# Experts' silu by tanh, exponentials first in ScalarE's step, and three layer norms applied by ScalarE

**Profiler page.** How to read it: one execution, slowest core, us unless ns; L and a number is a source line. 1 busy time by engine, 2 the same in 40 slices (tenths; PEclk the granted TensorE clock), 3 DMA queues, 4 the chain that set the end, 5 groups by cost and what they waited for, 6 DMA issues and landing times. The chain is left out here.

```text
span 1177.2 us, 14533 instructions
## 1 busy us (share of the span) xinstructions
PE 861.5 (73%) x4024; PEld 563.0 (48%) x4024; DVE 799.6 (68%) x1741; ACT 637.7 (54%) x1007; POOL 710.9 (60%) x619
## 2 busy tenths in 40 slices
PE   4286786855788998778789977668868798725364
PEld 2032332421346766534557653345767788513254
DVE  5478979886867867677877787995635554656501
ACT  1467374572388889549668864244625364313331
POOL 3697878769866557987847587756106631443133
PEclk9698797986889999888889988678979799756577
DMA  9545434336434666745446555332666465100020
GB/s 283 113 123 127 125 105 123 98 98 178 115 112 119 202 185 192 214 119 149 118 137 177 150 172 184 94 94 81 203 203 200 135 173 168 54 24 12 20 69 27
DMA packets 135377, 155.26 MB, mean 132 GB/s; under 512 B 16070, under 2 KB 85823, under 8 KB 135169
## 3 DMA queue, kind: packets, MB, share of 16 engines
q1 hardware_dynamic: 128208, 138.83, 41.5%
q0 software_dynamic: 7088, 15.51, 4.1%
HBM read 134.35 MB, written 23.25 MB: 134 GB/s over the span
## 5 line engine op out<-in xcount | busy, mean ns | idle before, releaser
L559 POOL TENSOR_TENSOR ring<-chan,ring 128x512 f32<-128x512 f32 x256 | 322.8, 1279 | 167.8 <-DVE ps L1178 89.6
L917 PE MATMUL ps<-ring,consts_s 128*128 128x512 f32 x512 | 299.2, 716 | 83.1 <-POOL ring L567 82.9
L668 ACT ACT_TABLE_LOAD x175 | 224.5, 1283 | 57.4 <-PE ps L957 16.6
L707 ACT ACTIVATE ps<-chan,neg_a 128x512 f32<-128x512 f32 x256 | 175.7, 690 | 135.0 <-DVE ring L1186 66.4
L939 PE MATMUL ps<-xgT,w_s 128*112 128x128 f32 x1104 | 202.8, 310 | 49.1 <-DVE act_s L1305 25.4
L917 PEld LDWEIGHTS ps<-ring,consts_s 128*128 128x128 f32 x512 | 108.6, 228 | 214.3 <-POOL ring L567 110.7
L939 PEld LDWEIGHTS ps<-xgT,w_s 128*112 128x112 f32 x1104 | 168.1, 191 | 73.6 <-issue 31.5
L567 POOL TENSOR_TENSOR ring<-ring 128x512 f32<-128x512 f32 x128 | 164.7, 1287 | 0.4
L940 PE MATMUL ps<-sel,bias_s 72*112 72x128 bf16 x552 | 127.7, 231 | 0.0
L1178 DVE TENSOR_TENSOR_SCAN ring<-ps,carry,ring 128x512 f32<-128x512 f32 x64 | 81.9, 1280 | 65.1 <-ACT ps L707 35.9
L1178 DVE TENSOR_TENSOR_SCAN ring<-ps,ring 128x512 f32<-128x512 f32 x64 | 78.0, 1218 | 47.0 <-ACT ps L707 37.3
(11 more groups left out here) (231 smaller groups left out, 1187.5 us busy)
## 6 DMA issues: line engine op xcount, KB each, us to landing
ring<-bc_scratch SPq DMA_DIRECT2D x128, 512.0 KB, 5.7
w_s<-in_w SPq DMA_DIRECT2D x92, 336.0 KB, 3.8
w_s<-in_w SPq DMA_DIRECT2D x92, 168.0 KB, 4.6
xg<-token_scratch SPq DMA_DIRECT2D x20, 256.0 KB, 5.6
expert_scratch<-yo SPq DMA_DIRECT2D x20, 256.0 KB, 5.8
dispatch_scratch<-ring POOLq DMA_DIRECT2D x1, 2064.0 KB, 10.7
chan<-dispatch_scratch SPq DMA_DIRECT2D x8, 258.0 KB, 2.8
res<-in_x SPq DMA_DIRECT2D x8, 256.0 KB, 13.3
```

The lines of the kernel that those rows point to most:

```text
L559: G.tensor_tensor(bx[:, g % UR, :], dtu[:, b % 2, h, :], bc[:, m % BCR, 0, :], ALU.mult)\
L668: S.preload_act_table_set(which)
L707: S.activation(dA[:, h, :], dt[:, b % 2, h, :], ACT.Exp, scale=neg_a[:, h, n:n + 1])\
L917: mm(yacc[:, h, :], ident, hc[:, (b * N + n) % CR, h, :], start=False, stop=(n == N - 1)).then_inc(acc_done, 1)
```

**Old kernel.**

- time, median of 3 runs: 1176.18 us (1174.64 to 1179.65)
- the profiled execution: time, span: 1178.96 us, 1177.2 us
- TensorE matmul busy: 861.5 us, 73%
- VectorE busy: 799.6 us, 68%
- GpSimd busy: 710.9 us, 60%
- ScalarE busy: 637.7 us, 54%
- VectorE applying the norms of input, ffn and attention (21.8 + 10.0 + 13.0): 44.8 us

**Computes.**

```python
x = x + mamba(layernorm(x))      # causal convolution, silu, 16 states per channel, gate silu(z)
x = x + experts(layernorm(x))    # 8 experts, top 2, softmax of the two logits
x = x + attention(layernorm(x))  # linear attention with decay, sigmoid gate
x = x + moe(layernorm(x))        # 8 experts, top 1, capacity 256, gelu

# mamba:   dt = softplus(...); dA = exp(dt * A[n]); h = dA * h + dt * B[n] * u; y += C[n] * h
# experts: a, g = split(x @ W1[e] + b1[e]); out += cw[e] * ((a * silu(g)) @ W2[e] + b2[e])
def layernorm(x, eps=1e-5):
    return (x - mean(x)) / sqrt(var(x) + eps)
```

**Patch.**

- The experts' silu(g) becomes tanh(g/2) on ScalarE, and VectorE computes ((tanh + 1) * g) and then (that * 0.5) * a, in two operations per tile in place of one. The PSUM bank of g is released by VectorE's first operation, not by ScalarE.
- Exp and tanh accept a set that holds both. ln still asks for the set of logarithms (which also serves exp), and the silu of the input stage for the set of silu (which also serves tanh).
- ScalarE's step begins with the saving of the scan's state, then the exponential of the second half, then that of the first half of the next step. Before, the two exponentials of a step stood apart, with input, routing and expert work between them.
- The norms of input, ffn and attention are applied by ScalarE as scale*x + shift. VectorE makes the shift, -mean*rstd, in one more small operation. The norm of the last block stays on VectorE.

```diff
-        LOG_EXP, SILU_TANH = "natural_log_exp_and_others", "silu_and_others"
+        LOG_EXP, EXP_TANH, SILU_TANH = "natural_log_exp_and_others", "exp_and_others", "silu_and_others"
+        EXP, TANH = (EXP_TANH, LOG_EXP), (EXP_TANH, SILU_TANH)
...
-            def tables(which):
-
-                if holds != [which]:
-                    S.preload_act_table_set(which)
-                    holds[:] = [which]
+            def tables(first, *others):
+
+                if not holds or holds[0] not in (first, *others):
+                    S.preload_act_table_set(first)
+                    holds[:] = [first]
...
+            def norm_apply(name, b, dst, scale, bias):
+                for j in range(NT):
+                    last = S.activation(dst(j), res[:, b, j, :], ACT.Identity, scale=scale[:, j:j + 1],
+                                        bias=bias[:, j:j + 1])
+                last.then_inc(xn_ready[name], 1)
...
-                tables(LOG_EXP)
+                tables(*EXP)
                 S.activation(dA[:, h, :], dt[:, b % 2, h, :], ACT.Exp, scale=neg_a[:, h, n:n + 1])\
                     .then_inc(exp_ready, 1)
...
+                if k == 2:
+                    act.wait_ge(shift_ready["in"], 1 if b == 0 else 2)
+                    if b:
+                        act.wait_ge(b_stored, 16 * b)
+                        after_read(act, "in.dt1", b - 1)
+                    norm_apply("in", b, lambda j: xn_a[:, j, :], rstd_in[:, b, :], shift_in[:, b, :])
...
+                if k == 5:
+                    i = b // PARTS
+                    act.wait_ge(shift_ready["ffn"], b + 1)
+                    if i and first_part(b):
+                        act.wait_ge(xs_scattered[(i - 1) % 2], ((i - 1) // 2 + 1) * PARTS * 2 * NT * 16)
+                    norm_apply("ffn", b, lambda j: xn_f[:, b % PARTS, j, :], rstd["ffn"], shift["ffn"])
...
-                    tables(SILU_TANH)
-                    S.activation(sg[:, j % 2, :], gate, ACT.Silu).then_inc(silu_ready, 1)
+                    tables(*TANH)
+                    S.activation(sg[:, j % 2, :], gate, ACT.Tanh, scale=0.5).then_inc(tanh_ready, 1)
...
+                if k == 3:
+                    act.wait_ge(shift_ready["attn"], b + 1)
+                    if b:
+                        after_read(act, "attn.T", b - 1)
+                    norm_apply("attn", b, lambda j: x2n[:, j, :], rstd["attn"], shift["attn"])
...
             for t in range(STEPS):
+                for b, k in parts_at(t, 1):
+                    if 0 <= k < N:
+                        keep_state(b, k)
                 for b, k in parts_at(t, 0):
+                    if 0 <= k < N:
+                        decays(b, k, 1)
+                for b, k in parts_at(t, -1):
                     if 0 <= k < N:
                         decays(b, k, 0)
...
-                for b, k in parts_at(t, 1):
-                    if 0 <= k < N:
-                        keep_state(b, k)
-                for b, k in parts_at(t, 0):
-                    if 0 <= k < N:
-                        decays(b, k, 1)
...
-                for part, bank, free, made in ((1, gate, silu_ready, gate_done), (0, up, act_ready, gu_done)):
+                for part, bank, free, made in ((1, gate, gate_read, gate_done), (0, up, act_ready, gu_done)):
...
+                V.scalar_tensor_tensor(out=shift[name][:, :], in0=mv[name][:, :, 0], scalar=-1.0, in1=rstd[name][:, :],
+                                       op0=ALU.mult, op1=ALU.mult).then_inc(shift_ready[name], 1)
...
-                    dve.wait_ge(silu_ready, j + 1)
-                    dve.wait_ge(gu_done, j + 1)
+                    dve.wait_ge(tanh_ready, j + 1)
                     if j >= AR:
                         wait_outputs_of(dve, j - AR)
-                    V.tensor_tensor(act_s[:, j % AR, :], up, sg[:, j % 2, :], ALU.mult).then_inc(act_ready, 1)
+                    V.scalar_tensor_tensor(out=act_s[:, j % AR, :], in0=sg[:, j % 2, :], scalar=1.0, in1=gate,
+                                           op0=ALU.add, op1=ALU.mult).then_inc(gate_read, 1)
+                    dve.wait_ge(gate_read, j + 1)
+                    dve.wait_ge(gu_done, j + 1)
+                    V.scalar_tensor_tensor(out=act_s[:, j % AR, :], in0=act_s[:, j % AR, :], scalar=0.5, in1=up,
+                                           op0=ALU.mult, op1=ALU.mult).then_inc(act_ready, 1)
```

More of the change, by code:

```diff
@@ L185, in build_program @@
         var2, r0_2, rt_2, rstd_2 = (sb(f"{what}_moe", [P, 2, NT]) for what in ("var", "r0", "rt", "rstd"))
+        shift = {n: sb(f"shift_{n}", [P, NT]) for n in ("ffn", "attn")}
+        shift_in = sb("shift_in", [P, NB, NT])
         eps_s = sb("eps_s", [P, 1])
@@ L243, in build_program @@
         rstd_ready = {n: sem(f"rstd_ready_{n}") for n in LN}
+        shift_ready = {n: sem(f"shift_ready_{n}") for n in LN if n != "moe"}
         xn_ready = {n: sem(f"xn_ready_{n}") for n in LN}
@@ L270, in build_program @@
         gu_done = sem("gate_up_done")
-        silu_ready = sem("silu_ready")
+        tanh_ready = sem("tanh_ready")
+        gate_read = sem("gate_read")
         act_ready = sem("act_ready")
@@ L786, in experts, with experts_tanh @@
                             .then_inc(has_read(f"o{g}", i), 1)
-            def experts_silu(i, k):
+            def experts_tanh(i, k):
                 if k in TILE_AT:
@@ L868, in _ @@
                 for i, k in batches_at(t, D_E):
-                    experts_silu(i, k)
+                    experts_tanh(i, k)
                 for b, k in parts_at(t, D_C):
@@ L1131, in newton_of_inputs @@
                 refine(r0_in[:, parts, :], rt_in[:, parts, :], mv_in[:, parts, :, 1], EPS, rstd_in[:, parts, :])
+                V.scalar_tensor_tensor(out=shift_in[:, parts, :], in0=mv_in[:, parts, :, 0], scalar=-1.0,
+                                       in1=rstd_in[:, parts, :], op0=ALU.mult, op1=ALU.mult)\
+                    .then_inc(shift_ready["in"], 1)
             def stats_into(to, name, b):
@@ L1195, in inputs @@
                 if k == 2:
[L1196 to L1199, removed]
                     if first_part(b):
@@ L1226, in route @@
                     newton("ffn", b)
-                    if i and first_part(b):
-                        dve.wait_ge(xs_scattered[(i - 1) % 2], ((i - 1) // 2 + 1) * PARTS * 2 * NT * 16)
-                    norm_apply("ffn", b, lambda j: xn_f[:, part, j, :], mv["ffn"], rstd["ffn"])
                 if k == 8:
@@ L1326, in attention @@
                     newton("attn", b)
-                    if b:
-                        after_read(dve, "attn.T", b - 1)
-                    norm_apply("attn", b, lambda j: x2n[:, j, :], mv["attn"], rstd["attn"])
                 before_k = 0.0 if first_part(b) else carry_kv[:, 0:1]
```

**Forecast.** Where experts run beside the scan, TensorE was taken as nearly full and ScalarE as the other limit. Winning 18 us of TensorE's idle time and 20 us of scan waits gave 38 us less, 1138 us, range 1100 to 1170.

**Outcome.** Run time went up by 1.5%.

The changed kernel takes 1196.86 us (median of 4, 1193.83 to 1198.85) beside 1177.91 us for the kernel before (median of 4): ratio 1.0148, 95% interval 1.0112 to 1.0185, clear of noise. The ratios here are estimates on record, each with its interval; they need not equal the quotient of the two medians, which is 1.0161 for this pair. The profiled execution took 1193.83 us, its span 1191.8 us.

The account below looks back on a forecast made before the run.

Parts of the forecast that it names:

- exponentials first takes away a quarter of the scans' waits, 20 us: Scan, 240 to 960 us: exponentials first in ScalarE's step saves 20 of the 80.5 us that VectorE's scans wait.
- About 70 loads go, 90 us of ScalarE: Expert tiles beside the scan: tanh ends silu's table swapping, about 70 of 175 loads go, 90 us of ScalarE.
- The sum: Whole kernel: 18 us from TensorE's idle time plus 20 us from exponentials first, tail nothing; 38 us less, 1138 us.
- the two stretches: About 360 to 480 and 600 to 720 us, experts during the scan; TensorE idles 10 and 13 us, 18 counted won.
- VectorE ends even, ScalarE some 44 us lighter: Whole kernel: VectorE gives up 44.8 us of norms, gains 51 us; ScalarE loses 90 us of loads, gains 46 us.
- The strongest way to slower: Gate bank freed by VectorE, ScalarE waiting early for the scan: TensorE's 25.4 us product wait doubles, 1202 us; slower 0.10.

**Why the prediction was wrong.**

The forecast was 38 us less; the median came out 19 us more, 1196.86 us beside 1177.91.

**Main cause: the order of ScalarE's step.** With the former order put back and all else as changed, the kernel took 1170.27 us beside 1180.4 us for the kernel before (ratio 0.9911), where the whole change has 1.0148: the order costs about 2.4%. Of the three parts of the change it is the only one whose undoing alone made the kernel faster than before. Exponentials first means that ScalarE, which works in program order, waits at the head of each step for VectorE's product of the step before and then for VectorE's scan of this step, and only then turns to the evictions, norms and tanh that TensorE and VectorE wait for. Of the 2.4%, moving just the exponential of the next step's first half behind the tanh gave 1.3 back (1.0148 to 1.0013); the rest lies with the state and the second half's exponential standing ahead of the step's other work.

**The step that failed: "exponentials first takes away a quarter of the scans' waits, 20 us".** It took away more of the wait than that: in the part of the scan in which expert tiles run (its steps 57 to 128 of 128) VectorE waited 78.2 us for exponentials before and 17.8 us after. But it was counted as time, and the price was left out: in that part VectorE's wait for the tanh of its tiles is 52.4 us, where the silu cost it 8.4. Against the kernel with tanh and norms in the former order, the two waits together grew from 46.6 to 70.2 us, and that part of the scan is 22 us longer (499.1 and 476.7 us). The part ahead of it is 10 us longer (329.1 and 319.1), and the part behind the scan 6 us shorter (363.6 and 369.6).

**Two parts of the change cure the same wait.** The tanh removes table loads ahead of exponentials, the order puts exponentials ahead of the rest. With tanh and norms in the former order the wait for exponentials in the part with experts is already down to 37.2 us, so the order could take only 19 more, and it added 43 us of waiting for the tanh. In the kernel with silu and the norms on VectorE the order took 55 us of that wait, which other waits of VectorE used up: its idle time in that part stayed at 113 us. There the order costs only 0.4% (1186.45 us beside 1180.4). The lengths of the stages, each from one execution, fit this. In the part with experts the order costs 4 us with the silu and 22 to 23 with the tanh, wherever the norms stand. In the part ahead of the tiles it costs 10 us with the norms on ScalarE, and 0 to 4 with them on VectorE.

**"About 70 loads go, 90 us of ScalarE": right, but no time came of it.** 71 went. The sum took 18 us for it, out of the 23 us in which TensorE idled in the two stretches; TensorE's idle time there is 10.6 and 16.7 us after, so none was won, and this term of the sum failed as well. With the tanh alone (former order, norms on VectorE) the kernel took 1182.52 us beside 1179.34 (ratio 1.0075): no faster, and by its interval a little slower. With silu put back in the changed kernel it took 1187.61 us beside 1180.4 (ratio 1.0055, and 1.0148 with the tanh), although 87 loads came back. With the tanh alone the part of the scan with experts is 9 us shorter: VectorE lost 45 us of waiting for exponentials, but got 23 us more work on balance, the second product of its tiles above all, and other waits took another 13. The part ahead of the experts is 6 us longer; 29 table loads stand there instead of 26, since a logarithm now finds the set of exp and tanh in place, and VectorE waits 29.6 us for exponentials there, 22.9 before. The part behind the scan is 7 us longer, and why stays open: VectorE's wait for the tanh of its tiles is 56.6 us there, but before the change it waited 70.6 for silu and matmuls together. Nor was it tried apart what the second product, the sets and the later release of the bank each cost.

**"VectorE ends even, ScalarE some 44 us lighter": nearly right.** VectorE is 809.5 us busy beside 799.6; the second product took 50.9 us, the norms gave back 44.8. ScalarE is 55 us lighter: one identity takes 479 ns for an expected 484, but four in a row take 1.63 us because they overlap, so that the 96 took 39 us and not 46. The norms on ScalarE bring about 1.6% in the former order (ratios 1.0075 without them, 0.9911 with), or 1.1% by the medians. In the new order it is 0.5% (1.0195 and 1.0148), which the intervals do not separate from nothing. The norms on ScalarE were not run by themselves, with the silu and the former order. The difference fits the cause, since in the new order they too stand behind the wait for the scan. The Trainium skill, "ScalarE: Activation LUTs", section "What ACT_TABLE_LOAD costs", gives 186 ns + 0.833 ns per element and 93 ns for each operand that is a column; for 128 elements and two columns that is an estimate of 479 ns, and the trace agrees.

**The strongest way to slower came in part.** It named ScalarE's early wait for the scan, late evictions and TensorE's wait for VectorE's product, and the early wait is what came. It had a chance of 0.10, and the early wait was given no size. Its 1202 us, near the measured 1196.86, is in part luck: it was reckoned from a doubling of TensorE's wait for the product. That wait rose from 25.4 to 42.9 us between 240 and 960 us, but that is not what the order does: in the part of the scan with experts it is 31.9 us in the changed kernel and 29.5 us with the former order.

**What to carry to other kernels.**

On an engine that works in program order, an instruction moved forward takes its own wait with it, and all that it overtakes then waits as well: before moving it, read what releases it, and list who waits for the work behind it. Two changes that cure the same wait do not add; size the second on the trace of the first. A table load saved is worth at most what the engine behind it idles for, less what the substitute function costs on the next engine.

**What the runs showed of the hardware.**

A change of table set costs the load and hardly more. ScalarE in the kernel before:

```profile
405.22 0.69 ACT L707 ACTIVATE ps<-chan,neg_a 128x512 f32<-128x512 f32 x1
405.93 1.28 ACT L668 ACT_TABLE_LOAD   x1
407.22 0.49 ACT L795 ACTIVATE sg<-ps 112x384 f32<-112x384 f32 x1
```

The load begins 0.02 us after the exponential has ended, and the silu 0.01 us after the load: 1.3 us in all. Of the 175 loads of this trace, 141 begin within 0.05 us of the end of ScalarE's instruction before, and behind none does ScalarE idle for more than 0.24 us. The Trainium skill, "ScalarE: Activation LUTs", section "What ACT_TABLE_LOAD costs", has the same 1283 ns for the load but adds about 1380 ns of drain for each switch; this trace shows no such drain, and the measurement decides.

A late norm cost TensorE more than its wait: slower matmuls followed. In the changed kernel TensorE did nothing from 147.9 to 151.3 us, and then the convolution ran at a granted clock of 0.50, the lower level of 1.2 GHz; in the kernel before it was at work in that stretch, and its convolution had 1.00, 2.4 GHz. First the changed kernel, then the one before (length; busy time of TensorE's matmuls, its weight loads, VectorE, ScalarE and GpSimd; granted clock, DMA share, GB/s):

```profile
147.90:151.30 3.40, 0.00 (x0) 0.00 (x0) 3.37 (x4) 2.88 (x7) 3.40 (x4) 0.96 0.16 58
153.30:157.50 4.20, 4.20 (x5) 1.85 (x6) 2.18 (x3) 3.06 (x4) 2.05 (x2) 0.50 0.06 19
```

```profile
147.90:151.30 3.40, 3.40 (x10) 1.48 (x9) 3.33 (x8) 0.27 (x1) 0.95 (x2) 1.00 0.49 145
153.80:157.40 3.60, 3.60 (x9) 1.68 (x10) 1.94 (x3) 3.01 (x4) 2.95 (x4) 1.00 0.67 146
```

At 0.93 us instead of 0.46 a matmul, the five of this stretch cost TensorE 2.3 us more, beside the 3.52 us of the wait. This is one place and no cause of the whole loss: over the profiled execution the mean granted clock is 0.838 in the changed kernel and 0.837 in the kernel before.
